# Two attention stages whose steps get one order for each engine in place of one shared order

**Trace summary.** The page is one execution under the profiler, slowest core; times in us unless marked ns, Lnnn a source line. Parts: engine busy times, 40 slices in busy tenths (PEclk is TensorE's granted clock), DMA queues, the critical chain, the costliest instruction groups (busy, mean ns, idle before and its releaser), DMA issues. The chain is left out here.

```text
span 3044.4 us, 35132 instructions
## 1 busy us (share of the span) xinstructions
PE 2764.6 (91%) x13440; PEld 1717.4 (56%) x13440; DVE 1725.8 (57%) x3223; ACT 1064.2 (35%) x1937; POOL 931.9 (31%) x905
## 2 busy tenths in 40 slices
PE   5888888998999999999999994899999998769997
PEld 3555554654556555555556563466666665656665
DVE  5665572224766764766763225788888885443223
ACT  1444343112534434434434110344444443312222
POOL 3212210002322322222221001366666667433004
PEclk8999999998999999999999996899999999879998
DMA  4122131004000000000000100000000001052223
GB/s 132 27 45 47 23 58 56 0 1 136 0 1 1 1 1 1 1 1 1 1 14 0 67 1 28 17 13 15 15 12 15 15 15 34 7 213 82 64 65 99
DMA packets 53366, 100.64 MB, mean 33 GB/s; under 512 B 10128, under 2 KB 34832, under 8 KB 52048
## 3 DMA queue, kind: packets, MB, share of 16 engines
q1 hardware_dynamic: 49608, 88.94, 10.3%
q0 software_dynamic: 3072, 8.39, 0.9%
q10 hardware_dynamic: 520, 1.07, 0.2%
HBM read 54.32 MB, written 18.61 MB: 24 GB/s over the span
## 5 line engine op out<-in xcount | busy, mean ns | idle before, releaser
L1168 PE MATMUL ps<-back 128*128 128x512 f32 x576 | 292.1, 598 | 26.3 <-ACT back L1208 25.4
L1203 ACT ACTIVATE back<-ps,front 128x128 f32<-128x128 f32 (+7 forms) x256 | 189.3, 739 | 245.4 <-DVE front L1243 244.8
L825 DVE TENSOR_REDUCE front<-ps 128x1 f32<-128x512 f32 (+3 forms) x384 | 197.3, 553 | 114.3 <-PE ps L681 87.6
L1208 ACT ACTIVATE back<-ps 128x512 f32<-128x512 f32 x288 | 171.4, 595 | 206.2 <-PE ps L1159 206.1
L1287 POOL TENSOR_SCALAR back<-back,front 128x128 f32<-128x128 f32 (+5 forms) x192 | 143.6, 748 | 290.6 <-DVE front L1254 282.4
L1159 PEld LDWEIGHTS ps<-front,back 128*128 128x128 f32 x1152 | 142.4, 141 | 112.7 <-issue 87.4
L1243 DVE TENSOR_REDUCE front<-ps 128x1 f32<-128x128 f32 (+7 forms) x256 | 194.1, 758 | 8.8
L786 ACT ACTIVATE back<-ps 128x1024 f32<-128x1024 f32 (+1 forms) x192 | 149.8, 809 | 137.1 <-PE ps L703 136.3
L1279 POOL TENSOR_TENSOR back<-back 128x512 f32<-128x512 f32 x72 | 91.5, 1271 | 333.0 <-DVE back L1236 332.9
L1821 DVE TENSOR_TENSOR_SCAN back<-ps,back 128x512 f32<-128x512 f32 x128 | 155.7, 1217 | 47.5 <-PE ps L1645 47.5
L1159 PE MATMUL ps<-front,back 128*128 128x128 f32 x1152 | 174.1, 274 | 1.9 <-DVE back L1258 0.9
(11 more groups left out here) (308 smaller groups left out, 5760.2 us busy)
## 6 DMA issues: line engine op xcount, KB each, us to landing
whole<-l_w SPq DMA_DIRECT2D x32, 512.0 KB, 15.0
front<-back SPq DMA_DIRECT2D x128, 64.0 KB, 2.0
rounded<-rounded SPq DMA_DIRECT2D x120, 64.0 KB
rounded<-front SPq DMA_DIRECT2D x120, 64.0 KB
xg<-front SPq DMA_DIRECT2D x1, 6016.0 KB, 32.3
front<-xg SPq DMA_DIRECT2D x47, 128.0 KB, 2.2
yg<-front SPq DMA_DIRECT2D x47, 128.0 KB, 1.7
front<-l_win SPq DMA_DIRECT2D x1, 4640.0 KB, 13.4
```

Source lines behind the costliest of these rows:

```text
L825: e.tensor_reduce(self.nm[u % 2][:, r, t, h:h + 1], self.bank(step)[:, 0:n], AX.X, ALU.max, negate=True).then_inc(D.sem, 1)
L1168: e.matmul(PS[:, 7, :], self.V[:, j, G % 4 * 128:G % 4 * 128 + 128], self.turned(("turn", n, j)), start=(j == 0), stop=(j == qt)).then_inc ...
L1203: e.activation(self.P[n % 2][:, h, :nk], s[:, :nk], ACT.Exp, bias=st[:, 0, h:h + 1], scale=1.0, accum_out=st[:, 1, h:h + 1]).then_inc(A.se ...
L1208: e.activation(self.turned(step), self.bank(step), ACT.Copy).then_inc(A.sem, 1)
```

**Starting point.**

| what | before |
|---|---|
| median of 3 runs | 3046.64 us (3041.91 to 3047.48) |
| the profiled execution, its span | 3046.18 us, 3044.4 us |
| PE busy | 2764.6 us, 91% |
| DVE busy | 1725.8 us, 57% |
| ACT busy | 1064.2 us, 35% |
| POOL busy | 931.9 us, 31% |
| mean granted TensorE clock | 0.954 |

**Reference program.**

```python
# layer 0: 16 heads of 16, 2 batches of 1024 tokens
q = rope(xn @ Wq); k = rope(xn @ Wk); v = xn @ Wv
scores = q @ k.T / sqrt(16), causal
x += softmax(scores) @ v @ Wo + ffn0(xn)
# layer 1: 16 query heads, 4 key/value heads, head size 128, 2 batches of 1024
q = rope(xn @ Wq.T); k = rope(xn @ Wk.T); v = xn @ Wv.T
attn = softmax(causal(q @ k.T / sqrt(128))) @ v
x += ((sigmoid(xn @ Wgslc.T) + sigmoid(xn @ Wgswa.T)) * attn) @ Wo.T + ffn1(xn)
```

**Patch.** In both attentions `order(engine)` now builds one list for each engine. Every step gets a place in time, measured in units' lengths (layer 0, where a unit with q = 1 has length 2) or in slots (layer 1, 8 a unit), and `LAG` shifts all steps of one kind on one engine; the list is sorted by these places. The ring of PSUM banks is dealt in the order of the tensor engine's list. Steps that held several instructions (`max`, `proj`, `end`) are taken apart into steps of one instruction. Where the lists no longer guarantee an order between engines, a wait is written out. The instructions on data, their sizes and buffers stay the same. The core of the diff:

```diff
+    FIRST, PROJ, TURN, OUT, BEGIN = (-0.05, 0.8), (-0.35, 0.5), 0.25, (0.05, 1.05), 0.2
+    LAG = {"pe": {"mt": 0.15, "s2": -0.1, "pv": 0.05},
+           "act": {"proj": 0.1, "v": -0.2, "s2": -0.15, "o": -0.05, "at": -0.2},
+           "dve": {"mt": 0.1},
+           "pool": {"turn": -0.05, "proj": 0.1, "s2": -0.3}}
...
-        def merge(*lists):
-            at = [((i + 0.5) / len(l) * r, n, i) for n, (l, r) in enumerate(lists) for i in range(len(l))]
-            for _, n, i in sorted(at):
-                order.add(*lists[n][0][i])
...
-        def second(u):
-            out = []
-            for j in range(self.blocks(u)):
-                out += [("s2", u, j, 0)] + [("pv", u, j - 1)] * (j > 0) + [("s2", u, j, 1)]
-            return out + [("pv", u, j), ("o", u)]
...
-            lists = [(second(u), 1)]
-            if u < 15:
-                lists.append((first(u + 1), 0.85))
-            if u == 8:
-                lists.append(([("ot", 7)] + outs(0), 1))
-            elif u > 0:
-                lists.append(([("ot", u - 1)], 0.6))
-            if k < 3 and u % 4 == 1:
-                lists.append((proj(k + 1), 0.9))
-            merge(*lists)
-            if k < 3 and u % 4 == 1:
-                order.add("kq", 2 * k + 2)
...
+        p, a, d, g = self.orders = [self.order(k) for k in ("pe", "act", "dve", "pool")]
+        self.pn, self.an, self.dn, self.gn = [{s: i + 1 for i, s in enumerate(s for s in o if s[0] != "kq")}
+                                              for o in self.orders]
...
+    def order(self, engine):
+        steps, lag = [], self.LAG[engine]
+        length = [1 + q for _, _, _, q in self.units]
+        begin = [self.BEGIN + sum(length[:u]) for u in range(17)]
+        pe, act, dve, pool = (engine == k for k in ("pe", "act", "dve", "pool"))
+        def add(t, *step):
+            steps.append((t + lag.get(step[0], 0.0), len(steps), step))
+        def proj(k, at, reach):
+            for n, (x, tt) in enumerate((x, tt) for x in range(2) for tt in range(2)):
+                t = at + reach * (n + 0.5) / 4
+                if pe or dve:
+                    add(t, "proj", k, x, tt, 0)
+                    add(t, "proj", k, x, tt, 1)
+                elif pool:
+                    add(t, "turn", k, x, tt)
+                    add(t, "proj", k, x, tt)
+                else:
+                    add(t, "proj", k, x, tt)
+        def first(u, at, reach):
+            q = self.units[u][3]
+            if u == 0:
+                s1 = [(t, 0, h) for h in range(4) for t in range(4)]
+            else:
+                s1 = [(t, r, h) for t in range(4) for r in range(q + 1) for h in range(4)]
+            if pe or dve:
+                for n, s in enumerate(s1):
+                    add(at + reach * (n + 0.5) / len(s1), "s1", u, *s)
+            if dve:
+                if q:
+                    add(at + reach, "less", u)
+                add(at + reach, "high", u)
+                add(at + reach, "max", u)
+            if not pool:
+                add(at + reach, "mt", u)
+        def second(u):
+            n = self.blocks(u)
+            for j in range(n):
+                t = begin[u] + length[u] * (j + 0.3) / (n + 0.5)
+                for i in range(2):
+                    if not dve and not (pool and self.cut(u, j) is None):
+                        add(t + i * 0.5 * length[u] / (n + 0.5), "s2", u, j, i)
+                if pe:
+                    add(t + length[u] / (n + 0.5), "pv", u, j)
+            if act:
+                add(begin[u + 1], "o", u)
+            if pe:
+                add(begin[u + 1] + self.TURN, "ot", u)
+            if dve:
+                add(begin[u + 1] + self.TURN, "recip", u)
+                add(begin[u + 1] + self.TURN, "ot", u)
+        proj(0, -2.0, 0.5)
+        if act:
+            add(-1.2, "kq", 0)
+        for b in range(2):
+            for i in range(8):
+                if pe or act:
+                    add(begin[8] + 0.05 * i / 8 if b else -1.4 + 0.05 * i, "v", b, i)
+        first(0, -1.0, 0.8)
+        for u in range(16):
+            second(u)
+            if u < 15:
+                first(u + 1, begin[u] + length[u] * self.FIRST[0], length[u] * self.FIRST[1])
+            if u % 4 == 1 and u < 13:
+                proj(u // 4 + 1, begin[u] + length[u] * self.PROJ[0], length[u] * self.PROJ[1])
+        for b in range(2):
+            for n, i in enumerate((0, 2, 4, 6)):
+                t = begin[8 * b + 8] + self.TURN + self.OUT[0] + (0.02 if b else self.OUT[1]) * n / 4
+                if pe or act:
+                    add(t, "at", b, i)
+                if pe or dve:
+                    add(t, "out", b, i)
+        return [s for _, _, s in sorted(steps)]
...
-        for step in self.order.steps:
+        for step in self.orders[0]:
...
+            elif kind == "high":
+                u = step[1]
+                w.wait_ge(D, self.dn["less", u] if self.units[u][3] else self.dn["s1", u, 3, 0, 3])
+                if u > 0:
+                    w.wait_ge(self.products, self.pn["mt", u - 1])
+                e.tensor_copy(self.M[:, :, :, 0], self.nm[u % 2][:, 0]).then_inc(D.sem, 1)
...
+    TURN, SPREAD, MUL = 10.7, 6, 1.7
+    LAG = {"pe": {"proj": 2.3, "score": -0.3, "turn": 0.3, "mul": 0.3, "out": -1.2, "v": 0.6},
+           "act": {"v": -0.4, "exp": -0.3, "turn": 0.3, "o": 1},
+           "dve": {"rope": 2.7, "inverse": 0.6, "gated": 1, "end": 2, "sum": -0.2},
+           "pool": {"end": -1.7}}
...
-        for n, (G, qt) in enumerate(units):
-            for j in range(qt + 1):
-                slot = 8 * n + 10 + 8 * j // (qt + 1)
-                turn[slot] = ("turn", n, j)
-                mul[slot + 2] = ("mul", n, j)
...
+        for n, (G, qt) in enumerate(self.units):
+            t = 8 * n
+            for h in range(4):
+                if pe:
+                    add(t + 2 * h, "score", n, h)
+                if dve:
+                    add(t + 2 * h + 0.6, "masked", n, h)
+                    add(t + 2 * h + 0.6, "max", n, h)
+                    add(t + 2 * h + 2.5, "inverse", n, h)
+                    add(t + 2 * h + 2.5, "gated", n, h)
+                if act:
+                    add(t + 2 * h + 1.5, "exp", n, h)
+                if (dve and h == 3) or (pool and h < 3):
+                    add(t + 2 * h + 2.5, "end", n, h)
+            for j in range(qt + 1):
+                x = t + self.TURN + self.SPREAD * j / (qt + 1)
+                if pe or act:
+                    add(x + 0.2, "turn", n, j)
+                if pe:
+                    add(x + 0.3 + self.MUL, "mul", n, j)
+            if act:
+                add(t + self.TURN + self.SPREAD * qt / (qt + 1) + 0.4 + self.MUL, "o", n)
+        for G in range(8):
+            first = 64 * G
+            for i, x in enumerate((12, 14, 16, 18)):
+                out(first + 64 + x, G, 2 * i)
+            for h, x in zip(range(-1, 4), (8, 16, 18, 24, 26)):
+                proj(first + x + 0.1, G, 1, h)
+            for h, x in zip(range(-1, 4), (40, 44, 48, 52, 56)):
+                if G < 7:
+                    proj(first + x + 0.1, G + 1, 0, h)
+        for i in range(8):
+            value(64 * 4 + 12.11 + 0.01 * i, 1, i)
+        return [s for _, _, s in sorted(steps)]
...
                 if n > 1:
                     w.wait_ge(self.products, self.pn["turn", *self.last(n - 2)])
+                    w.wait_ge(self.results, self.dn["inverse", n - 2, h])
...
```

More of the change, by code:

```diff
@@ L558, in plan @@
         self.slot = {}
[L559 to L569, removed]
+        for step in p:
+            if step[0] in ("v", "at"):
@@ L570, in plan @@
                 self.slot[step] = ring.take("a", step)
-                p.add(*step)
-                a.add(*step)
-            elif kind == "mt":
+            elif step[0] == "mt":
                 self.slot[step] = ring.take("ad", step)
[L575 to L578, removed]
+            elif step[0] in ("proj", "s1", "out", "ot"):
                 self.slot[step] = ring.take("d", step)
[L580 to L600, removed]
@@ L649, in pe @@
         w.wait_ge(self.scaled, 2)
-        for step in self.order.steps:
+        for step in self.orders[0]:
             kind = step[0]
             if kind == "proj":
-                _, k, x, tt = step
+                _, k, x, tt, i = step
                 tok = slice(k // 2 * 1024 + tt * 512, k // 2 * 1024 + tt * 512 + 512)
                 c = slice(k % 2 * 128, k % 2 * 128 + 128)
[L656 to L660, removed]
+                o = self.take(w, step)
+                for j in range(2):
+                    t = e.matmul(o, self.W[x][i][:, j, c], XNT[:, j, tok], start=(j == 0), stop=(j == 1))
+                t.then_inc(P.sem, 1)
             elif kind == "v":
@@ L752, in act @@
             e.activation(self.W[0][i], self.W[0][i], ACT.Copy, scale=0.25).then_inc(self.scaled.sem, 1)
-        for step in self.order.steps:
+        for step in self.orders[1]:
```

(194 more changed lines are left out.)

155 lines of the change are left out of this document (34 added, 121 removed).

**Effect.** The kernel now needs 2.6% less time.

The changed kernel took 2968.29 us (median of 8 runs, 2965.30 to 2970.22), the kernel before 3046.08 us (8 runs). The ratio is 0.9744, 95% interval 0.9733 to 0.9755: 77.8 us faster. The profiled execution took 2967.6 us, its span is 2965.8 us.

The account below looks back on a forecast made before the run. Both attentions were taken as bound by the tensor engine (PE), leaving its idle time and clock to gain. Terms 17 + 14 + 13 + 14 = 58 us, less 15 for new waits, made 43: 3004 us, range 2965 to 3038.

Parts of the forecast that it names:

- allowance of 15 us for new waits: Both attentions: 15 us taken off the summed gain, because three shared banks are now emptied by engines in their own orders.
- The distance from `turn` to `mul` stays almost the same ... I take 14 of some 46 us as gone: Layer 1: `turn` to `mul` 1.8 slots for 2, the copy placed elsewhere in the scalar engine's list; 14 us gain.
- The clock is already 1.00: Layer 1: granted clock read as 1.00, so no clock gain was counted there.
- The wait for the causal cut in layer 0: Layer 0, before `pv`: placing it behind both `s2` of the next block removes 14 of 20.7 us.
- The wait for the maxima: Layer 0, before `mt`: standing 2.8 us behind the last `s1`, it loses 17 of 20.3 us of waits.
- The clock in layer 0: Layer 0: granted clock 0.94 costs some 27 us; fewer gaps give half back, 13 us.
- The rival: A step moved ahead blocks its engine, PE waits 1 us in each of 64 units: near 3089 us; chance of slower 0.12.

**Why the prediction was right in direction and too small.**

It named the time as 3004 us in a range of 2965 to 3038; the measured 2968.3 us lies just inside, 36 us from the forecast and 3 from the edge. That it lies inside is owed to the width of the range and not to the working, which gave a little over half of the gain. It had the sizes of the two layers the wrong way round: 44 us forecast in layer 0, before an allowance of 15 us for new waits, and 14 in layer 1; the stages measured 27.2 and 53.2.

**The main cause of the outcome is the order of the vector engine in layer 1.** Before the change, the vector engine took the inverse and the gate product of one head, which need that head's exp, ahead of the mask and maximum of the next head, which exp needs in turn. An engine works through its list in order (the vector engine waited 214.9 us for exp and only 7.1 for the score product of the mask that stood behind). That closed a loop: max, exp, inverse, gate product, next mask, next max. Exp waited 244.8 us for maxima, the inverse 214.9 us for exp, and the copies of the transpositions, behind exp on the scalar engine, came late for the product with v. With inverse, gate product and scaling of one head exchanged with mask and maximum of the next in the old kernel, and nothing else changed, layer 1 took 933.7 us in place of 983.6, and the whole kernel 3000.2 us against 3044.1. With those steps alone put back ahead of the next maximum in the changed kernel it took 3040.0 us in place of 2968.3. The Trainium skill says in "Trainium Architecture — The Big Picture", section "Inside one NeuronCore", that each engine has its own instruction stream and that only semaphores tie them; the two traces agree (the inverse waited 214.9 us for exp with later work behind it, and 2.9 us once exchanged).

What the runs show is that the order is the cause. They don't separate two ways in which it works: the loop itself, and a gate product that the old order placed where it took 1.14 us in place of 0.16 beside an addition on GpSimd. Of PE's 19 waits for the copy 17, with 24.5 of the 25.4 us, end 3.2 to 3.4 us behind the start of such a gate product. If each of the 17 cost PE the full 0.98 us by which the gate product was longer, that would be 17 us, an estimate; the rest of these waits would be left to the loop and to the rotation that stands before the gate product. The exchange undid all of it at once.

**The step that failed** is "The distance from `turn` to `mul` stays almost the same ... I take 14 of some 46 us as gone". It looked at the engine that waits (PE) and the instruction named as the releaser (the copy), compared their places, and found them unchanged. What held the copy was the vector engine, ahead of the exp that stands before the copy on the scalar engine. The lags in the diff, 0.6 for the inverse and 1 for the gate product on the vector engine, already put both behind the next maximum. In the trace 39.1 us of the stage's 47.7 us of idle time on PE went, where the forecast was 14 of some 46.

**"The clock is already 1.00"** in layer 1 was read from one stretch of 100 us in its middle. Over the whole stage it was 0.98 and became 0.99, and PE busy time for the same matmuls fell by 14.1 us. That term was missing.

**The wait for the causal cut in layer 0** was forecast to lose 14 of 20.7 us and lost 20.3. The reason given, that the product with v (`pv`) stands behind both score products of the next block, holds in part: made alone in the old kernel, that move takes the wait to 11.8 us and makes the layer 14.5 us shorter, and with it alone undone the changed kernel's wait is 25.2 us and its layer takes 508.4 us in place of 454.8. The rest of the wait went with other places in the new lists; which ones was not run.

**The wait for the maxima** was forecast to lose 17 of 20.3 us, since the transposition of the maxima (`mt`) is moved by 2.8 us on PE, more than the longest wait. It lost 8.2. The move is a place in a list, not a delay: with `mt` put directly behind the first pass in the new lists PE waited 27.0 us, so from there the move removed 14.9 us. But 11.0 of these came back as waits before the second pass, which needs the transposed maxima (12.9 us with the move, 1.9 without). The layer took 468.9 us without it and 454.8 with it; 4.5 of these 14.1 us are idle time and 9.6 PE busy time, at a granted clock of 0.92 in place of 0.95.

**The clock in layer 0** was forecast to give 13 us. PE busy time fell by 10.2 us, with the granted clock at 0.95 after 0.92: about right.

**The allowance of 15 us for new waits** was of the right kind for layer 0: its idle time fell by 17.0 us although the waits for the cut and for the maxima lost 28.5, so 11.5 us came back, as longer waits for the DMA (9.2 to 12.5 us), for exp and the vector engine's copies in the second pass (7.3 to 12.9), and for the copies before the output product (2.7 to 5.1 us for those by the scalar engine). In layer 1 little came back (2.7 us, before the transpositions).

**The rival,** that a step moved ahead in one list blocks an engine for others, did not show as a loss in the changed kernel. That lists of their own can also lose is shown by one run: with inverse, gate product and scaling put back ahead of the next maximum, layer 1 took 1003.4 us with the new lists, where the shared one gave 983.6. Whether it loses in the rival's way is not shown.

What stays open: in layer 0 the gains of single moves don't add up. Moving `pv` gives 14.5 us in the old order and 53.6 in the new one; moving `mt` gives 14.1 in the new one and costs 6.1 in the old one, there on top of the move of `pv`. That the moves hang on each other through the places of the first pass is a guess: these were not changed alone.

**What to carry to other kernels.**

If engines share one list of steps, look at every engine whose list puts a consumer of a result ahead of work that others wait for, and follow a wait of the bottleneck back through the engines until the place where one of them waits with ready work behind it; the releaser that the profile names is only the last link. Exchanging two adjacent steps on one engine gave 44 of the 78 us here. Moving a step later on the waiting engine can send the wait on to the consumers of that step: the later `mt` lost 6.1 us in one order and gained 14.1 in another. And the clock can make a wait cost more than its length.

**What the runs showed of the hardware.**

**A wait of PE can cost again as clock.** In the kernel before, around a wait of 2.31 us for the maxima at 247.84 (windows: start:end, length, busy time of PE, PEld, DVE, ACT and POOL, granted clock, DMA share, GB/s):

```profile
236.00:242.00 6.00, 5.40 (x34) 3.00 (x32) 4.71 (x9) 2.91 (x5) 3.51 (x5) 1.00 0.00 0
242.00:247.00 5.00, 3.52 (x10) 1.52 (x8) 2.88 (x6) 0.21 (x1) 1.24 (x2) 1.00 0.01 2
247.00:249.00 2.00, 1.16 (x8) 0.86 (x12) 0.69 (x3) 0.94 (x3) 1.26 (x2) 0.69 0.00 0
249.00:256.00 7.00, 6.05 (x30) 4.10 (x26) 1.93 (x4) 4.25 (x7) 1.20 (x3) 0.50 0.39 64
256.00:258.00 2.00, 2.00 (x10) 0.22 (x10) 0.29 (x1) 0.94 (x1) 0.00 (x0) 0.50 0.44 74
258.00:266.00 8.00, 7.74 (x52) 5.10 (x48) 3.60 (x9) 4.89 (x5) 0.00 (x0) 1.00 0.56 93
```

The granted clock was 1.00 (2.4 GHz) until 247, within the wait, fell between 247 and 249, was 0.50 (1.2 GHz) for the 9 us from 249 to 258, and 1.00 again behind. Two 128x512 products of the second pass took 1.22 us at the lower level and 0.68 us at the higher. The Trainium skill, "TensorE: Matmul & The Clock Gate", section "Part 1: The HAM clock gate", knows these two levels and lays the lower one to a lack of activity; this trace agrees, in that the level fell at a wait. That most of a wait's price can be clock was not expected: 30.7 of 53.6 us of layer 0 with the product with v (`pv`) put back to its old place in the new lists, 9.6 of 14.1 with the transposition of the maxima (`mt`) put back. It is not always so: with `pv` moved alone in the old kernel it was 2.3 of 14.5 us, and in layer 1 14.1 of 53.2.

**A small vector instruction can wait inside itself for GpSimd.** The gate product, 128 x 1 elements from two SBUF operands, has a median of 160 ns, but took 1.14 us at 999.22 in the kernel before, where it started 0.14 us after GpSimd's 1.27 us addition and ended with it. Its mean was 427 ns before (109.4 us in all) and 206 ns after (52.8 us); with inverse, gate product and scaling put behind the next maximum in the old kernel, and nothing else changed, it was 204 ns:

```profile
L1254 DVE TENSOR_TENSOR front<-back,front 128x1 f32<-128x1 f32 x256 | 52.2, 204 | 8.8
```

That is most of the 63 us by which the vector engine's busy time fell: the exchange put a mask and a maximum on PSUM between the rotation, which releases GpSimd's addition, and the gate product. The Trainium skill, "SBUF — State Buffer", section "SBUF: two separate sides", has this as an exclusive lock on the port pair that both engines share, held for a whole instruction and asked for by a vector operation with two SBUF inputs when the GpSimd instruction reads SBUF, as this addition does; the trace agrees (1.14 us in place of 0.16). It is not only the vector engine's time: 75 of the 256 gate products took over 0.25 us in the kernel before, and 17 of them are followed by a wait of PE of 1.2 to 1.7 us for the copy. How much of layer 1's gain is due to this rather than to the open loop was not separated.
